# A modulated block: first-stage products from split fp32r operands, LayerNorm with two-scalar and wide broadcast operations

### What is the reference?

```python
h = _layernorm(x, axis=-1) * (1 + ca) + sa          # ca, sa: one row of 128 for each sequence
# inside _L0_attn_ref(h, ...):
z = rmsnorm(u, pre_norm_w) @ in_proj_w.T            # 128 -> 3 * 128
zc = z.transpose(0, 2, 1)
z_pre = conv_general_dilated(zc, short_w, (1,), [(2, 0)], feature_group_count=3 * D) + short_b   # 3 taps, causal
x2, x1, v = jnp.split(z_pre, 3, axis=1)
xv = x1 * v
# yconv: causal convolution of xv with a filter of 256 taps per channel (by FFT)
y = (yconv + xv * D_skip[None, :, None]) * x2
y = y.transpose(0, 2, 1) @ out_proj_w.T + u         # then a gated MLP, and a routed FFN after a second layernorm
```

### Which lines change?

The operands of the seven first-stage products are split into fp32r parts: `win_hi`, `win_lo` once at the start, and `hT_hi` (ScalarE's copy out of PSUM) and `hT_lo` (a subtraction on VectorE) in every step. Each product is three matmuls, high by high, high weights by low input, and low weights by high input. `hT` now has two columns of zeros ahead of each sequence, so that every tap multiplies all 512 columns. LayerNorm is four operations with two scalars each, (x - mean) * rstd, in place, and then one 512-wide product and one 512-wide sum with the modulation rows broadcast over the two tiles of a sequence. The new tiles take more SBUF; 7 Toeplitz blocks instead of 8 lie in the space that is free early, and 3 instead of 2 in the space of the first stage's tiles.

```diff
--- before.py
+++ after.py
@@ -61,6 +61,7 @@
     NG = TOK // GT
     NT = TOK // P
     SEQ = GT // length
+    PADDED = length + 2
     FFC = 3
     FW = ff // FFC
     HC = hidden // P
@@ -69,7 +70,7 @@
     NCG = P // CG
     HW = 3 * P
     QUAD = 4
-    EARLY, LATE = 8, 2
+    EARLY, LATE = 7, 3
     assert batch * QUAD == P and CG == 2 * QUAD and EARLY + LATE <= NCG <= 2 * EARLY + LATE
     assert length == 2 * P and SEQ == 2 and ff % FFC == 0 and FW <= P
     sc, setup_w = setup_columns(batch, poles, length)
@@ -124,11 +125,10 @@
                 def sb0(name, width, dt=F32):
                     return phase1_only.enter_context(nc.sbuf_tensor(name, [P, width], dt))
 
-                win_x1 = sb0("win_x1", P)
-                win_taps = sb0("win_taps", 6 * P)
+                win_hi, win_lo = (sb0(f"win_{h}", 7 * P, F32R) for h in ("hi", "lo"))
                 silu_c = sb0("silu_c", batch)
                 mod1 = sb0("mod1", SEQ * 2 * P)
-                hT = [sb0(f"hT{i}", GT) for i in range(2)]
+                hT_hi, hT_lo = ([sb0(f"hT{i}_{h}", SEQ * PADDED, F32R) for i in range(2)] for h in ("hi", "lo"))
                 hnorm, acc1, accv, xvT = (sb0(n, GT) for n in ("hnorm", "acc1", "accv", "xvT"))
 
             toep_late = sb1("toep_late", LATE * toep_w)
@@ -213,6 +214,12 @@
 
         def group(s):
             return res[:, ds(s * GT, GT)]
+
+        def unpadded(t, lag=0):
+            return t[:, :].rearrange("p (b t) -> p b t", t=PADDED)[:, :, 2 - lag:2 - lag + length]
+
+        def by_sequence(ap):
+            return ap.rearrange("p (b t) -> p b t", t=length)
 
         def xv_group(s):
             return xv[:, :].rearrange("p (c t) -> p c t", t=NT)[:, :, ds(s * TILES, TILES)]
@@ -458,7 +465,7 @@
                     i.then_inc(S["hnorm_s"], 1)
                 if has(s, 2, loop):
                     act.wait_ge(S["trh"], s - 1)
-                    act.activation(hT[odd][:, :], bank[0][:, :], ACT.Copy).then_inc(S["hT_s"], 1)
+                    act.activation(unpadded(hT_hi[odd]), by_sequence(bank[0][:, :]), ACT.Copy).then_inc(S["hT_s"], 1)
                 if has(s, 1, loop):
                     hold(act, "h_s", s)
                     for j in range(TILES):
@@ -624,13 +631,17 @@
 
                 dve.wait_ge(S["win_in"], 16)
                 dve.wait_ge(S["rows_in"], 32)
-                dve.tensor_scalar(win_x1[:, :], win_sb[:, P:2 * P], C("pre_w"), None, ALU.mult).then_inc(S["win_scaled"], 1)
+                dve.tensor_scalar(win_full[:, 6 * P:], win_sb[:, P:2 * P], C("pre_w"), None, ALU.mult)
                 for k in range(3):
                     for n, at_w in enumerate((0, 2 * P)):
                         at = (3 * n + k) * P
-                        i = dve.scalar_tensor_tensor(win_taps[:, at:at + P], win_sb[:, at_w:at_w + P], C("pre_w"), taps_row[:, at:at + P],
+                        i = dve.scalar_tensor_tensor(win_full[:, at:at + P], win_sb[:, at_w:at_w + P], C("pre_w"), taps_row[:, at:at + P],
                                                      ALU.mult, ALU.mult)
-                i.then_inc(S["win_scaled"], 1)
+                i.then_inc(S["win_full_s"], 1)
+                dve.wait_ge(S["win_full_s"], 1)
+                dve.tensor_copy(win_hi[:, :], win_full).then_inc(S["win_hi_s"], 1)
+                dve.wait_ge(S["win_hi_s"], 1)
+                dve.tensor_tensor(win_lo[:, :], win_full, win_hi[:, :].bitcast(F32), ALU.subtract).then_inc(S["win_scaled"], 1)
                 dve.wait_ge(S["gT_mm"], 1)
                 for k in range(2):
                     i = dve.tensor_copy(gT[:, :].rearrange("p (b k) -> p k b", k=2)[:, k, :], bank[4][:, k * batch:(k + 1) * batch])
@@ -690,9 +701,20 @@
                     tap(1).then_inc(S["tap1"], 1)
                     dve.wait_ge(S["tap1"], s - 2)
                     tap(2).then_inc(S["conv_s"], 1)
+                if has(s, 2, loop):
+                    dve.wait_ge(S["hT_s"], s - 1)
+                    dve.tensor_tensor(unpadded(hT_lo[odd]), by_sequence(bank[0][:, :]), unpadded(hT_hi[odd]).bitcast(F32), ALU.subtract).then_inc(S["hT_low"], 1)
                 if has(s, 0, loop):
+                    h = tiles(group(s))
+                    dve.wait_ge(S["rstd1_s"], s + 1)
+                    for j in range(TILES):
+                        i = dve.tensor_scalar(tok(s, j), tok(s, j), mv[:, 2 * j:2 * j + 1], rstd[:, j:j + 1], ALU.subtract, ALU.mult)
+                    i.then_inc(S["xhat_s"], 1)
                     dve.wait_ge(S["mod1_in"], (s + 1) * 16)
-                    normalise(s, lambda j: tok(s, j), lambda j: tok(s, j), mod1, (0, 2), (1, 2), "cent_s", "rstd1_s").then_inc(S["h_s"], 1)
+                    dve.wait_ge(S["xhat_s"], s + 1)
+                    dve.tensor_tensor(h, h, per_sequence(mod1, 0, 2), ALU.mult).then_inc(S["cent_s"], 1)
+                    dve.wait_ge(S["cent_s"], s + 1)
+                    dve.tensor_tensor(h, h, per_sequence(mod1, 1, 2), ALU.add).then_inc(S["h_s"], 1)
 
             EARLY_POLES = 6
 
@@ -813,6 +835,9 @@
         @block.gpsimd
         def _(pool):
             pool.memset(filt_p, 0.0).then_inc(S["filt_zero"], 1)
+            for t in hT_hi + hT_lo:
+                i = pool.memset(t[:, :].rearrange("p (b t) -> p b t", t=PADDED)[:, :, 0:2].bitcast(F32), 0.0)
+            i.then_inc(S["pad_zero"], 1)
             pool.memset(half[:, :], -0.5).then_inc(S["half_set"], 1)
             pool.wait_ge(S["half_set"], 1)
 
@@ -901,24 +926,22 @@
             for k, row in enumerate((5, 6)):
                 i = pe.transpose(bank[4][:, k * batch:(k + 1) * batch], mod_sb[:, row * P:(row + 1) * P], ident[0:batch, 0:batch])
             i.then_inc(S["gT_mm"], 1)
-            pe.wait_ge(S["win_scaled"], 2)
+            pe.wait_ge(S["win_scaled"], 1)
             pe.wait_ge(S["gT_s"], 1)
+            pe.wait_ge(S["pad_zero"], 1)
 
             def transposes(dst, src):
                 for j in range(TILES):
                     i = pe.transpose(dst[:, j * P:(j + 1) * P], src[:, j * P:(j + 1) * P], ident)
                 return i
 
-            def by_sequence(ap):
-                return ap.rearrange("p (b t) -> p b t", t=length)
-
-            def with_taps(dst, h, first):
+            def with_taps(dst, odd, first):
 
                 for lag in range(3):
                     at = (first + 2 - lag) * P
-                    i = pe.matmul(by_sequence(dst[:, :])[:, :, lag:], win_taps[:, at:at + P],
-                                  by_sequence(h[:, :])[:, :, 0:length - lag], start=lag == 0, stop=lag == 2,
-                                  skip_group_check=True)
+                    for n, (w, h) in enumerate(((win_hi, hT_hi), (win_hi, hT_lo), (win_lo, hT_hi))):
+                        i = pe.matmul(by_sequence(dst[:, :]), w[:, at:at + P], unpadded(h[odd], lag),
+                                      start=lag == 0 and n == 0, stop=lag == 2 and n == 2)
                 return i
 
             def step(s, odd, loop=False):
@@ -926,6 +949,7 @@
                     pe.wait_ge(S["hnorm_s"], s - 1)
                     if has(s, 3, loop):
                         pe.wait_ge(S["hT_s"], s - 2)
+                        pe.wait_ge(S["hT_low"], s - 2)
                     transposes(bank[0], hnorm).then_inc(S["trh"], 1)
                 if has(s, 4, loop):
                     pe.wait_ge(S["xvT_s"], s - 3)
@@ -934,15 +958,18 @@
                 if has(s, 3, loop):
                     if has(s, 4, loop):
                         pe.wait_ge(S["x2_s"], s - 3)
-                    with_taps(bank[3], hT[1 - odd], 0).then_inc(S["zx2_s"], 1)
+                    with_taps(bank[3], 1 - odd, 0).then_inc(S["zx2_s"], 1)
                 if has(s, 2, loop):
                     pe.wait_ge(S["hT_s"], s - 1)
                     if has(s, 4, loop):
                         pe.wait_ge(S["conv_s"], s - 3)
-                    pe.matmul(z_bank(0, odd, 2)[:, :], win_x1[:, :], hT[odd][:, :], start=True, stop=True).then_inc(S["z_s"], 1)
+                    pe.wait_ge(S["hT_low"], s - 1)
+                    for n, (w, h) in enumerate(((win_hi, hT_hi), (win_hi, hT_lo), (win_lo, hT_hi))):
+                        i = pe.matmul(by_sequence(z_bank(0, odd, 2)[:, :]), w[:, 6 * P:], unpadded(h[odd]), start=n == 0, stop=n == 2)
+                    i.then_inc(S["z_s"], 1)
                     if has(s, 4, loop):
                         pe.wait_ge(S["acc_s"], (s - 3) * 2)
-                    with_taps(z_bank(1, odd, 2), hT[odd], 3).then_inc(S["z_s"], 1)
+                    with_taps(z_bank(1, odd, 2), odd, 3).then_inc(S["z_s"], 1)
 
             phase1(pe, step)
 

```

More of the change, by code:

```diff
@@ L172, in adaln_block @@
         win_sb = y_all[:, mod_at + (MOD + 11) * P:mod_at + (MOD + 14) * P]
+        win_full = y_all[:, mod_at + (MOD + 14) * P:mod_at + (MOD + 21) * P]
         raw_sb = x2T[:, TOK - raw_w:TOK]
@@ L176, in adaln_block @@
```

(6 more changed lines are left out.)

### What does the profiler show before the change?

How to read it: one execution, slowest core, us unless ns; L and a number is a source line. 1 busy time by engine, 2 the same in 40 slices (tenths; PEclk the granted TensorE clock), 3 DMA queues, 4 the chain that set the end, 5 groups by cost and what they waited for, 6 DMA issues and landing times.

```text
span 675.9 us, 11124 instructions
## 1 busy us (share of the span) xinstructions
PE 600.0 (89%) x3062; PEld 425.1 (63%) x3062; DVE 508.8 (75%) x1079; ACT 396.4 (59%) x913; POOL 230.9 (34%) x249
## 2 busy tenths in 40 slices
PE   1399999986634599999999999999999999999997
PEld 0144444444423477778777787777877778777775
DVE  4888788710012589898898988989889888898884
ACT  6266777850113157565576665767657666575655
POOL 1554554520002044341442414524245142451430
PEclk9999999998875799999999999999999999999999
DMA  7835561009856101101011110110100101101001
GB/s 223 233 102 160 170 197 52 31 10 347 282 181 264 40 0 40 32 26 52 16 39 31 39 39 17 38 44 26 39 29 25 54 16 39 31 23 54 16 0 31
DMA packets 50704, 52.15 MB, mean 77 GB/s; under 512 B 1840, under 2 KB 47744, under 8 KB 50432
## 3 DMA queue, kind: packets, MB, share of 16 engines
q1 hardware_dynamic: 50688, 51.95, 24.1%
HBM read 43.28 MB, written 8.67 MB: 77 GB/s over the span
## 4 chain that ended last, share of the span: by engine, by line
PE 68%; DMA 12%; DVE 10%; issue 4%; ACT 3%; POOL 1%; SPq 1%; DVEq 0%; ACTq 0%; POOLq 0%
PE bank L988 30%; PE bank L1006 19%; PE bank L1058 6%; DMA convolved<-y_stage 5%; PE bank L919 5%; DMA mod<-modulation 5%; PE bank L909 4%; PE bank L1023 2%; DVE res L650 2%; DVE hid L722 1%; DVE res L659 1%; DVE hid_lo L329 1%; DMA modulation<-xv 1%; DMA xv<-convolved 1%; PE bank L942 1%
## 5 line engine op out<-in xcount | busy, mean ns | idle before, releaser
L329 DVE TENSOR_TENSOR hid_lo<-hid,hid_hi 128x512 fp32r<-128x512 f32 x176 | 150.4, 861 | 26.2 <-ACT hid_hi L516 23.9
L515 ACT ACTIVATE hid<-bank,w_sb 128x512 f32<-128x512 f32 x112 | 76.8, 686 | 77.5 <-PE bank L988 71.7
L919 PE MATMUL bank<-hT,win_taps 128*128 128x512 f32 (+2 forms) x192 | 89.2, 601 | 0.0
L988 PE MATMUL bank<-h2T_hi,w_hi 128*128 128x512 f32 x208 | 86.3, 415 | 1.6 <-DVE h2T_lo L725 1.5
L988 PE MATMUL bank<-h2T_hi,w_lo 128*128 128x512 f32 x208 | 82.3, 396 | 0.0
L988 PE MATMUL bank<-h2T_lo,w_hi 128*128 128x512 f32 x208 | 82.3, 396 | 0.0
L1006 PE MATMUL bank<-hid_hi,w_down_hi 128*128 128x512 f32 x192 | 80.5, 419 | 1.0 <-DVE hid_lo L329 0.3
L821 POOL TENSOR_SCALAR rstd<-mv 128x4 f32<-128x4 f32 x32 | 7.3, 230 | 206.0 <-DVE mv L673 205.9
L821 POOL TENSOR_SCALAR rms<-sumsq 128x4 f32<-128x4 f32 x32 | 8.7, 273 | 197.9 <-ACT junk L524 184.9
L516 ACT ACTIVATE hid_hi<-bank,w_sb 128x512 fp32r<-128x512 f32 x112 | 76.3, 681 | 0.0
L1006 PE MATMUL bank<-hid_hi,w_down_lo 128*128 128x512 f32 x192 | 75.7, 394 | 0.0
(11 more groups left out here) (115 smaller groups left out, 1182.7 us busy)
## 6 DMA issues: line engine op xcount, KB each, us to landing
toep_early<-filter SPq DMA_DIRECT2D x14, 1024.0 KB, 6.9
mod<-modulation SPq DMA_DIRECT2D x16, 384.0 KB, 3.5
mod<-modulation SPq DMA_DIRECT2D x16, 256.0 KB, 3.8
convolved<-y_stage SPq DMA_DIRECT2D x16, 256.0 KB, 3.7
xin<-x SPq DMA_DIRECT2D x16, 256.0 KB, 2.8
out<-res SPq DMA_DIRECT2D x16, 256.0 KB, 2.3
xv<-convolved SPq DMA_DIRECT2D x1, 3328.0 KB, 15.2
toep_late<-filter SPq DMA_DIRECT2D x2, 1024.0 KB, 7.9
```

The source lines that it names most:

```text
L329: engine.tensor_tensor(ring(hid_lo, k), ring(hid, k), ring(hid_hi, k).bitcast(F32), ALU.subtract).then_inc(S["lo_pool" if k in LO_POOL els ...
L515: act.activation(ring(hid, k), UB[q % 4][:, :], ACT.Relu, bias=bias)
L919: i = pe.matmul(by_sequence(dst[:, :])[:, :, lag:], win_taps[:, at:at + P], by_sequence(h[:, :])[:, :, 0:length - lag], start=lag == 0, st ...
L988: i = pe.matmul(dst, w[:, column:column + width], x[:, :], start=first, stop=last)
```

### What were the times without the change?

| what | us |
|---|---|
| median of 3 runs | 678.41 (678.03 to 678.44) |
| profiled execution: its own time / its span | 677.7 / 675.9 |
| busy: PE, DVE, ACT, POOL | 600.0, 508.8, 396.4, 230.9 |
| first stage, from about 18 us to the start of the convolution | 150.2 |
| stretch 50 to 85 us: busy PE, DVE, ACT, POOL | 33.05, 28.32, 25.91, 16.45 |
| stretch 100 to 150 us: the same | 47.60, 31.42, 35.20, 22.21 |
| chain of waits, at 131.48 us: three f32 products of 512 columns (L919) | 2.57 |
| chain of waits, at 130.60 us: eight transposes (L909) | 0.87 |
| first matmul of the convolution / first read of its results from DRAM | 150.18 / 198.46 |

### Did it help?

The kernel now needs 5.6% more time.

The changed kernel takes 716.88 us (714.96 to 717.01), against 678.42 us (678.03 to 679.13) for the kernel before: a ratio of 1.0557, 95% interval 1.0538 to 1.0576. It was forecast at 673.6 us; the time lies 36 us above the upper end of the range.

A forecast was written before the change was run, and what follows sets the result against it. It took ScalarE and VectorE, with their cross waits, to bound the first-stage step: 678.4 - 7.8 + 4 = 674.6 us, and perhaps 1 us more from shorter normalisation of the first steps gave 673.6, between 667 and 680.5.

The forecast's parts named there:

- TensorE was the limit of the later steps: First stage, later steps: seven f32 products and eight transposes take 6.87 us; 21 fp32r matmuls and the transposes would take 5.5.
- that loop falls out: First stage, prefetching steps: the chain of waits through the modulation load falls from 7.34 us to about 5.8 us.
- Four two-scalar operations take about 0.8 us: VectorE's normalisation: 2.14 + 1.14 us are replaced by about 0.8 + 1.4, plus 0.7 for the low part; step near 6.1.
- ScalarE and VectorE become the limit: First-stage step about 6.6 us with cross waits; eight steps gain 0.75 us and seven 0.25, about 7.8 us in all.
- The setup comes out even: Ahead of the steady steps: two wide splits of the weights and cheaper first steps come to about even.
- The late Toeplitz block costs 4 us: Second stage, bound by transfers at 264 GB/s: one block less prefetched moves 1 MB more there, adding 4 us.
- The strongest way to the other side: First stage: step stays at 6.9 us, prefetching steps gain only 0.3, late block costs 5: 681 us; chance of slower 0.18.

### Why was the prediction wrong?

**The main cause.** The new wait closed a ring of waits through three engines, and the way round it, not the work of any engine, set the step of the first stage. The new subtraction that makes `hT_lo` stands on VectorE behind the two taps. The taps wait for ScalarE's accumulator copy of an older group; that copy stands on ScalarE behind the copy to `hT` and the four squares; the copy to `hT` waits for the transposes; and these stand on TensorE behind twelve products that now wait for `hT_lo` of the group before. Each engine takes its instructions in order, so every step must go round: taps 1.45 us, low part 0.82, products 2.90, transposes 0.64, copy 0.49, squares 1.17, accumulator copy 0.80, 8.27 us in all, against 7.26 in the mean of the same fourteen steps before. That is 14.1 us of the 38.5; 16.9 more are the lower clock of TensorE, which came with this ring and was gone from 60 to 130 us in the kernels where the ring was cut or made shorter, and 7.6 the late first pass. Before, these products waited on VectorE's side only for the taps of the step ahead, TensorE was busy for 68.2 of 70 us, and a late step took 6.87 us. Three runs show the ring. With the subtraction ahead of the taps the kernel took 683.4 us instead of 716.9. With only the subtraction and its waits added to the kernel before, f32 products and all, it took 709.5 us (one run) instead of 677.2, at a granted clock of 1.00. With ScalarE's squares moved behind its accumulator copies, and so out of the ring, the step was about 7.1 us, 1.17 less, and the kernel took 687.1 us (one run). By the Trainium skill, page "TensorE: Matmul & The Clock Gate", section "Architectural detail: the array is 16× 32×32, not 1× 128×128", ScalarE and VectorE are strict FIFO. The trace agrees: VectorE idled from 148.2 to 151.2 us ahead of the taps, while the input of the subtraction behind them was ready from 149.4.

**The sum of what was measured.** Fourteen steps at 8.27 us would be 14.1 us more than before (115.8 - 101.6). Eleven of them took about 9.8 us, with a part of the products, and in the step shown the transposes too, at the lower clock level: 16.9 us more. The first pass was 7.6 us later: the first low part stood on VectorE behind the sums for the filter, and TensorE waited 9.4 us for it:

```profile
37.70 0.69 DVE L706 TENSOR_TENSOR hT_lo<-bank,hT_hi 128x512 fp32r<-128x512 f32 x1
38.54 0.77 PE L968 MATMUL bank<-hT_hi,win_hi 128*128 128x512 f32 x1 [9.37 <-DVE hT_lo L706]
```

Some 2.4 of the 7.6 us go with the new LayerNorm: with that of before put back into the changed kernel the first low part ran at 35.38 us and the second copy to `hT` came at 41.50 us instead of 43.93. The rest of the first stage gave 0.3 us back, the second stage cost 2.3 and what follows gave 1.6: 38.45 + 2.3 - 1.6 = 39.2 us, the difference of the spans.

**Without the ring the change gained nothing either.** With the subtraction ahead of the taps the second copy to `hT` still came at 44.52 us, 8.2 us later than before, for the first low part stood behind the same sums. The fourteen steps then took 100.6 us instead of 101.6, and the kernel 683.4 us against 677.2.

**Point by point.**
- *TensorE was the limit of the later steps, and 21 fp32r matmuls at 0.22 us make them cheaper than seven f32 products.* Right: the distance is 0.235 us, so 4.9 us instead of 6.0. It gained nothing, since TensorE was no longer the limit.
- *Only the two wide operations stay behind the modulation load, and that loop falls out.* Right: no load stands in the chain of those steps. With the new LayerNorm alone the steps there took 7.4 and 7.0 us in turn.
- *Four two-scalar operations take about 0.8 us.* Wrong: 1.12 us alone, 0.28 each, and 1.9 to 2.1 beside a product on GpSimd. The kernel before already had four operations of this size at 1.14 and at 2.14 us. And all four now wait for GpSimd's `rstd`, 0.9 to 1.7 us in the setup steps, where the centring of before needed only the mean. With the new LayerNorm alone the kernel was 0.46% slower [0.32, 0.60].
- *ScalarE and VectorE become the limit, and their cross waits make the step about 6.6 us.* This is the step that failed. It added up each engine's own work and put a guess on the waits between them; it did not go round the order of instructions with the new wait in it. The measured step was 9.48 us in the mean, and 8.27 at full clock, with every engine idle for a part of it. Even with the subtraction moved ahead of the taps it was 7.19, for the reason of the point before.
- *The setup comes out even.* Wrong by 7.6 us, above.
- *The late Toeplitz block costs 4 us.* The direction holds, and the size was less: the second stage became 2.3 us longer. It took 48.1 to 48.4 us in the three kernels measured with eight early blocks and 49.7 to 50.6 in the five with seven.
- *The strongest way to the other side: the low part ties the engines together, and the step stays at 6.9 us.* This named the mechanism, but its price was a guess: a step of 6.9 us and 681 us in all, against 9.48 and 716.9 measured. The rows for it were at hand. ScalarE's copy already waited for the transposes in every step, so a wait put ahead of the products passes straight on to it.
- *No clock effect was foreseen.* In the changed kernel TensorE idles about 2.2 us in each step and the granted clock of the stage was 0.86. With the squares moved and 1.07 us idle it was 1.00.

### What carries over to other kernels?

In a software pipeline over several in-order engines, price a new dependency by walking the ring: from the new wait through each engine's program order back to itself in the next step, with the durations of everything that stands ahead in each queue. Sums of each engine's own work are only a lower bound; here they came to 6.1 to 6.2 us for VectorE and ScalarE, and the ring to 8.27. Put an operation that another engine waits for ahead of those in its queue that wait for others, and when all engines become less busy at once, look for such a ring and not for a slow instruction.

### What did the runs show of the hardware?

- The lower clock level came back in most steps. At a step of 8.27 us with twelve products behind 2.24 us of idle time, eleven steps of fourteen ran part of their matmuls at 1.2 GHz (0.43 us apart), and again eleven of fourteen with the LayerNorm of before. With f32 products and 1.76 us idle in a step of 8.87 us the granted clock of the same stretch was 1.00. Why the one fell and the other did not was not tried further.
- A shorter ring paid twice: 1.17 us out of the step brought the kernel from 716.9 to 687.1 us, nearly 30 us, where fourteen steps of 1.17 are 16; most of the rest is the clock that came back.
- An f32 operation of VectorE with two scalars on a 128x128 tile in SBUF took 0.28 us alone (1.12 for four), about as long as one with a scalar and a second tensor (1.14 for four). Beside a product on GpSimd four took 1.9 to 2.1 us.
